# Half-angle weights for one head group per batch in hyperbolic self-attention, with PSUM evacuations and two key copies moved to VectorE

## What was changed

Group 3 of every batch but the last is computed with half the angle: cosh(d/2) = sqrt(1 + y/2) goes to Zr, sinh(d/2) = sqrt(y/2) replaces y in Y, POOL adds them as before, Ln is taken without the 1, and Exp with -2. DVE's squares of heads 12 to 15 of these batches are not made. ACT makes two roots for the group, the second behind a semaphore (`cosh_rdy`) of the first. Heads 5 and 7 go the way of the others, factor and excess on DVE, and `evacuate` is gone from ACT. Items 0 and 1 of every batch are copied by DVE, with a semaphore of its own (`s_tdve`), after the excess of head 3 of the batch before; the first batch's before the loop. DVE makes the factors of heads 4 and 5, and of 6 and 7, in pairs.

```diff
--- before.py
+++ after.py
@@ -228,19 +228,19 @@
         FEATS = 11
         FEATS_OF = {"UK": 4, "GK": 6, "UQ": 10, "GQ": 11}
         ITEMS_OF = {"UK": 2, "GK": 4, "UQ": 6, "GQ": 7}
-        EVAC = (5, 7)
 
         def u_count(n):
 
             return u_full[n % 2], 2 * (n // 2) + 2
 
-        def d_count(n):
-
-            return sum(m % H in EVAC for m in range(n + 1))
-
-        def g_count(n):
-
-            return n + 1 - d_count(n)
+        ITEMS_DVE = (0, 1)
+        s_tdve = sem("s_tdve")
+
+        def s_emptied(b, n):
+
+            on_dve = n in ITEMS_DVE
+            mine = [m for m in range(STI) if (m in ITEMS_DVE) == on_dve]
+            return (s_tdve if on_dve else s_tused), b * len(mine) + mine.index(n) + 1
 
         topS.close()
 
@@ -424,6 +424,16 @@
 
             return (ops[:, :, :].rearrange("p a n -> p (a n)"), bps[:, :])[t % 2]
 
+        cosh_rdy = sem("cosh_rdy")
+
+        def halved(b, g):
+
+            return g == G - 1 and b < B - 1
+
+        def z_count(b, g):
+
+            return 2 * (G - 1) * b + 2 * (g + 1)
+
         block = ctx.enter_context(nc.Block())
 
         @block.sync
@@ -746,7 +756,7 @@
                     return
                 p = b % 2
                 act.wait_ge(s_tfull, b * STI + n + 1)
-                if n == 0:
+                if n == 2:
                     wait(act, y_rdy, H * (b - 1))
                 src = tps[n % 2]
                 if S_ITEMS[n] == "GQ":
@@ -756,23 +766,22 @@
                     j = int(S_ITEMS[n][2])
                     act.copy(dst[:, p, j:j + 2, :], src[:, :].rearrange("p (g n) -> p g n", g=2)).then_inc(s_tused, 1)
 
-            def evacuate(b, h):
-
-                if not 0 <= b < B:
-                    return
-                n = b * H + h
-                act.wait_ge(*u_count(n))
-                wait(act, y_rdy, n - FR + 1)
-                act.activation(FB[:, n % FR], slot[n % 2][:, 0, :], ACT.Relu).then_inc(d_rdy, 1)
-
             def root(b, g):
 
                 if not 0 <= b < B:
                     return
                 k = G * b + g
                 v = Zr[:, R * k % ZR:R * k % ZR + R, :]
-                act.wait_ge(z_rdy, 2 * k + 2)
-                act.activation(v, v, ACT.Sqrt).then_inc(root_rdy, 1)
+                if halved(b, g):
+                    y = Y[:, R * k % YR:R * k % YR + R, :]
+                    act.wait_ge(y_rdy, R * k + R)
+                    wait(act, f_rdy, R * k - ZR + R)
+                    act.activation(v, y, ACT.Sqrt, scale=0.5, bias=1.0).then_inc(cosh_rdy, 1)
+                    act.wait_ge(cosh_rdy, b + 1)
+                    act.activation(y, y, ACT.Sqrt, scale=0.5).then_inc(root_rdy, 1)
+                else:
+                    act.wait_ge(z_rdy, z_count(b, g))
+                    act.activation(v, v, ACT.Sqrt).then_inc(root_rdy, 1)
 
             def log(b, g):
 
@@ -781,7 +790,7 @@
                 k = G * b + g
                 v = Y[:, R * k % YR:R * k % YR + R, :]
                 act.wait_ge(f_rdy, R * k + R)
-                act.activation(v, v, ACT.Ln, bias=1.0).then_inc(ln_rdy, 1)
+                act.activation(v, v, ACT.Ln, bias=0.0 if halved(b, g) else 1.0).then_inc(ln_rdy, 1)
 
             def exponential(b, g):
 
@@ -790,7 +799,7 @@
                 k = G * b + g
                 v = Y[:, R * k % YR:R * k % YR + R, :]
                 act.wait_ge(ln_rdy, k + 1)
-                act.activation(v, v, ACT.Exp, scale=-1.0).then_inc(w_rdy, 1)
+                act.activation(v, v, ACT.Exp, scale=-2.0 if halved(b, g) else -1.0).then_inc(w_rdy, 1)
 
             def out_copy(b, q):
 
@@ -877,18 +886,14 @@
                     act.preload_act_table_set("sqrt_and_others")
                 root(b, 2)
                 out_copy(b - 1, 1)
-                item_copy(b + 2, 0)
-                item_copy(b + 2, 1)
                 root(b, 3)
                 if 0 <= b < B:
                     act.preload_act_table_set("natural_log_exp_and_others")
                 log(b, 1)
                 if b == B - 1:
                     inverse_root_x(0)
-                evacuate(b + 1, 5)
                 exponential(b, 1)
                 log(b, 2)
-                evacuate(b + 1, 7)
                 exponential(b, 2)
                 item_copy(b + 2, 2)
                 if 0 <= b < B - 1:
@@ -992,7 +997,8 @@
                     return
                 what = S_ITEMS[n]
                 pe.wait_ge(s_feat, b * FEATS + FEATS_OF[what[0:2]])
-                wait(pe, s_tused, b * STI + max(n - 1, 0))
+                if n >= 2 or b:
+                    pe.wait_ge(*(s_emptied(b, n - 2) if n >= 2 else s_emptied(b - 1, STI - 1 - n)))
                 dst = tps[n % 2]
                 if what == "GQ":
                     parts = [(0, tt, GQ[:, tt].rearrange("p h f -> p (h f)")) for tt in range(TN)]
@@ -1011,7 +1017,8 @@
                 n, p = b * H + h, b % 2
                 g, r, rg, v = h // R, 32 * (h % R), 32 * (h // R), h % R
                 if h == 0:
-                    pe.wait_ge(s_tused, (b + 1) * STI)
+                    pe.wait_ge(*s_emptied(b, STI - 1))
+                    pe.wait_ge(*s_emptied(b, 1))
                 wait(pe, y_rdy, n - 1)
                 for kt in range(TN):
                     ins = pe.matmul(slot[n % 2][:, 0, kt * N:(kt + 1) * N], UKT[r:r + 32, p, g, kt * P:(kt + 1) * P],
@@ -1226,7 +1233,7 @@
                     if b == B - 1 and h in (6, 7):
                         if h == 6:
                             pe.wait_ge(wx_in, 16 * 8)
-                            pe.wait_ge(s_tused, B * STI)
+                            pe.wait_ge(*s_emptied(B - 1, STI - 1))
                         item(("kv0", "kv1")[h - 6], 0)
                     if h == 8:
                         turn_back(b - 2)
@@ -1437,19 +1444,23 @@
 
                 if n % R == 0:
                     wait(dve, pv_full, n - YR + R)
-                if n % H in EVAC:
-                    dve.wait_ge(*u_count(n))
-                    dve.wait_ge(d_rdy, d_count(n))
-                    dve.scalar_tensor_tensor(out=Y[:, n % YR], in0=slot[n % 2][:, 1, :], scalar=2.0 / DENOM_MIN,
-                                             in1=FB[:, n % FR], op0=ALU.min, op1=ALU.mult).then_inc(y_rdy, 1)
-                else:
-                    dve.wait_ge(g_rdy, g_count(n))
-                    dve.scalar_tensor_tensor(out=Y[:, n % YR], in0=slot[n % 2][:, 0, :], scalar=0.0,
-                                             in1=FB[:, n % FR], op0=ALU.max, op1=ALU.mult).then_inc(y_rdy, 1)
+                dve.wait_ge(g_rdy, n + 1)
+                dve.scalar_tensor_tensor(out=Y[:, n % YR], in0=slot[n % 2][:, 0, :], scalar=0.0,
+                                         in1=FB[:, n % FR], op0=ALU.max, op1=ALU.mult).then_inc(y_rdy, 1)
+
+            def item_copy(b, n):
+
+                if b >= B:
+                    return
+                p = b % 2
+                dve.wait_ge(s_tfull, b * STI + n + 1)
+                wait(dve, y_rdy, H * (b - 1))
+                dve.tensor_copy(UKT[:, p, 2 * n:2 * n + 2, :],
+                                tps[n % 2][:, :].rearrange("p (g n) -> p g n", g=2)).then_inc(s_tdve, 1)
 
             def square(b, h):
 
-                if not 0 <= b < B:
+                if not 0 <= b < B or halved(b, h // R):
                     return
                 n = b * H + h
                 dve.wait_ge(y_rdy, n + 2)
@@ -1675,6 +1686,8 @@
                 dve.wait_ge(t_full, T_AT[f"k{j}", 0] + 1)
                 dve.tensor_copy(KFT[:, 0, j, :], t_bank(f"k{j}", 0)).then_inc(t_dve, 1)
 
+            item_copy(0, 0)
+            item_copy(0, 1)
             for b in range(B):
                 square(b - 1, 14)
                 factor(b, 0, 1)
@@ -1683,16 +1696,18 @@
                 excess(b, 2)
                 factor(b, 3)
                 excess(b, 3)
-                factor(b, 4)
+                item_copy(b + 1, 0)
+                item_copy(b + 1, 1)
+                factor(b, 4, 5)
                 square(b, 0)
                 excess(b, 4, 5)
                 square(b, 2)
-                factor(b, 6)
-                excess(b, 6)
+                factor(b, 6, 7)
+                excess(b, 6, 7)
                 s_back_at(b - 2, 0)
                 square(b, 4)
                 factor(b, 8)
-                excess(b, 7, 8)
+                excess(b, 8)
                 square(b, 6)
                 factor(b, 9, 10)
                 excess(b, 9, 10)
```

## The computation

```python
q_norm_sq = jnp.sum(q * q, axis=-1, keepdims=True)
k_norm_sq = jnp.sum(k * k, axis=-1)[:, :, None, :]
qk = jnp.einsum('bhnd,bhmd->bhnm', q, k)
diff_sq = jnp.maximum(q_norm_sq + k_norm_sq - 2.0 * qk, 0.0)
denom = jnp.maximum((1.0 - CURV * q_norm_sq) * (1.0 - CURV * k_norm_sq), 1e-06)
cosh_arg = jnp.maximum(1.0 + 2.0 * CURV * diff_sq / denom, 1.0)
distance = jnp.where(cosh_arg > 1.0, jnp.arccosh(jnp.maximum(cosh_arg, 1.0 + 1e-12)), 0.0)
attn = jax.nn.softmax(-distance, axis=-1)
out = jnp.einsum('bhnm,bhmd->bhnd', attn, v)
```

## Where the time went without the edit

| | us |
|---|---|
| median of 3 runs | 886.62 |
| the three runs | 892.05, 886.62, 886.38 |
| the profiled execution, its own time | 891.15 |
| its span, first to last instruction | 889.1 |
| self-attention: first factor to the end of the last square, about | 62.34 to 338.70 |

### Profiler output for the unedited kernel

One profiled execution on the slowest core, in us unless ns is written; L12 is line 12 of the kernel. 1 busy time (PEld: TensorE's weight loads), 2 busy tenths in 40 slices (PEclk: granted clock), 3 DMA queues, 4 the chain that ended last, 5 costly groups with the idle time before them and its releaser, 6 DMA issues.

```text
span 889.1 us, 16678 instructions
## 1 busy us (share of the span) xinstructions
PE 710.9 (80%) x5484; PEld 471.4 (53%) x5484; DVE 670.4 (75%) x1642; ACT 579.5 (65%) x770; POOL 489.4 (55%) x578
## 2 busy tenths in 40 slices
PE   3335668787787787999999999999980799999970
PEld 2134346455464464444544444444430799999970
DVE  4669999999999998788789888888444355555534
ACT  2525899899999988145675766766641477777740
POOL 2225786877977885415043464553557266666660
PEclk9855555565565555569999999999995799999995
DMA  9970000000000200050230110000005122222219
GB/s 295 336 244 0 1 1 1 1 0 1 1 1 1 72 1 1 1 191 3 86 99 25 32 32 21 23 14 14 25 25 190 46 82 77 83 74 83 74 54 236
DMA packets 63011, 56.62 MB, mean 64 GB/s; under 512 B 9712, under 2 KB 57200, under 8 KB 62800
## 3 DMA queue, kind: packets, MB, share of 16 engines
q1 hardware_dynamic: 53648, 43.04, 16.7%
q0 software_dynamic: 5056, 10.43, 3.5%
q10 hardware_dynamic: 4224, 2.10, 1.0%
HBM read 25.97 MB, written 29.57 MB: 62 GB/s over the span
## 4 chain that ended last, share of the span: by engine, by line
PE 58%; DVE 22%; issue 9%; POOL 4%; DMA 3%; ACT 2%; ACTq 1%; DVEq 0%; SPq 0%; POOLq 0%
PE ops L1204 7%; PE slot L1309 7%; PE slot L1180 5%; PE slot L1017 5%; DVE S_YZ L1458 4%; PE bps L1322 4%; DVE S_FB L1429 4%; PE ops L1322 4%; PE slot L1188 4%; DVE S_YZ L1447 3%; PE bps L1054 3%; PE tps L1166 3%; DVE X_junk L1488 3%; PE ops L1040 2%; POOL rows L689 2%
## 5 line engine op out<-in xcount | busy, mean ns | idle before, releaser
L571 POOL TENSOR_TENSOR S_YZ<-S_YZ 128x512 f32<-128x512 f32 x128 | 189.4, 1516 | 60.1 <-ACT S_YZ L775 59.9
L826 ACT ACTIVATE B_W<-slot 128x1024 f32<-128x1024 f32 x128 | 131.2, 1026 | 92.0 <-PE slot L1188 92.0
L1488 DVE CUSTOM_DVE_ANT_0 X_junk<-tps,X_MB 128x512 bf16<-128x512 f32 x240 | 156.2, 688 | 32.2 <-PE tps L1166 31.3
L723 POOL DMA_INDIRECT picks<-F_ROUT,F_GOAL x94 | 104.8, 1115 | 72.5 <-DVE F_ROUT L1823 54.4
L1017 PE MATMUL slot<-S_UQT,S_UKT 32*128 32x256 f32 x256 | 81.4, 471 | 64.1 <-DVE S_YZ L1447 62.8
L1458 DVE SCALAR_TENSOR_TENSOR S_YZ<-S_YZ 128x1024 f32<-128x1024 f32 x64 | 109.0, 1722 | 0.0
L1017 PEld LDWEIGHTS slot<-S_UQT,S_UKT 32*128 32x128 f32 x256 | 54.9, 295 | 92.8 <-DVE S_YZ L1447 74.5
L689 POOL DMA_INDIRECT rows<-B_ROW,B_IDX x64 | 63.0, 985 | 48.6 <-DVE B_ROW L1559 28.3
L1429 DVE TENSOR_SCALAR S_FB<-slot 128x512 f32<-128x512 f32 x112 | 74.8, 684 | 17.2 <-PE slot L1021 16.4
L1021 PE MATMUL slot<-S_GQT,S_GKT 32*128 32x256 f32 x256 | 82.5, 440 | 0.0
L1166 PE MATMUL tps<-X_KFT,X_QFT 24*128 24x512 f32 x240 | 79.4, 520 | 3.4 <-DVE X_MX L1488 1.1
(11 more groups left out here) (289 smaller groups left out, 1596.7 us busy)
## 6 DMA issues: line engine op xcount, KB each, us to landing
rows<-S_blank SPq DMA_DIRECT2D x17, 1040.0 KB, 12.4
F_RIN<-rows SPq DMA_DIRECT2D x47, 130.0 KB, 2.1
B_W<-w1T SPq DMA_DIRECT2D x16, 256.0 KB, 4.4
F_W<-w2T SPq DMA_DIRECT2D x16, 256.0 KB, 5.0
X_CT<-ctxT SPq DMA_DIRECT2D x8, 256.0 KB, 4.6
B_W<-picks SPq DMA_DIRECT2D x8, 256.0 KB, 8.6
B_W<-picks ACTq DMA_DIRECT2D x8, 256.0 KB, 8.8
picks<-F_ROUT,F_GOAL POOLq DMA_INDIRECT x94
```

The lines of the kernel that those rows point to most:

```text
L571: g.tensor_tensor(Y[:, n % YR], Y[:, n % YR], Zr[:, n % ZR], ALU.add).then_inc(f_rdy, 1)
L723: g.indirect_dma_start(out=picks[:, :], out_offset=bass.IndirectOffsetOnAxis(ap=GOAL[:, s, i:i + 1], axis=0), in_=ROUT[:, s, i, :], in_off ...
L826: act.activation(W[:, at:at + 2, 2 * j:2 * j + 2, :].rearrange("p h t n -> p h (t n)"), E_BANKS[k % 2][:, :, :], ACT.Exp, scale=SCALE).the ...
L1488: dve.tensor_tensor_reduce(out=junk[:, i, :], in0=bank, in1=MB[:, c % 2, t, :], scale=1.0, scalar=-3.0e38, op0=ALU.add, op1=ALU.max, accum ...
```

## Timing with the edit

The kernel now needs 0.56% less time.

| | before | after |
|---|---|---|
| median, us | 887.18 (16 runs, 885.15 to 892.05) | 882.59 (16 runs, 878.13 to 887.91) |
| ratio, 95% interval | | 0.9944 [0.9925, 0.9962] |
| the profiled execution, its own time (span) | 891.15 (889.1) | 879.52 (877.8) |
| self-attention in it, first factor to last square | 62.34 to 338.70 | 62.60 to 331.80 |

Faster by 0.56%, 4.6 us by the medians: in the direction that was forecast, inside the forecast's range (872.5 to 887.0), and about half of its size (9.3).

What follows compares the result with a forecast made beforehand. DVE was taken as the bound of self-attention, ACT as the floor: six middle batches save 9.0 us, the first 1.5, the last loses 1.2, together -9.3, from 886.62 to 877.3 us; 8-in-10 range 872.5 to 887.0.

Steps and rivals of the forecast that it cites:

- What bounds the kernel: Self-attention's six middle batches: DVE, busy 199.13 of 207.33 us, is the bound; ACT follows 13.5 us below.
- ACT's sum of 196.2: ACT's work in six middle batches after the change, up from 193.8; the floor, so at most 11.1 us can go.
- DVE, part by part: DVE per batch: squares -4.1, factors +1.2, key copies +1.2, waits +0.2, sum -1.5; ends -2.4 and +0.7.
- self-wait, score waits: DVE per batch: head 8 standing alone and PE delivering heads 4 to 7 in pairs cost 0.2, between 0 and 0.33.
- 1.13 if it meets no add and 2.27 if it meets one at its start: Cost in us of the one square left at a batch's end on DVE; the middle, 1.7, was taken.
- DVE can move up to 4.5 us ahead of ACT, so I charge nothing: Batch head: ACT's exponential permits DVE's next batch at 263.6 instead of 268.17, so no wait was charged.
- if PE kept its place: Batch head: with PE's first score still behind two products, about 0.6 of the saving would become a DVE wait.
- First and last batch: Self-attention's end batches: first 1.5 us shorter; last 1.2 longer, from two more factors with all squares kept.
- ACT and PE give half of it back: Rival, chance 0.15: PE's in-order queue, with key items waiting for ACT's copies, costs DVE 4.0 in six batches; 881.3.
- The rise of the granted clock: PE's clock rising as PE waits less; gave 0.04 of the half-given-back case's chance to faster.
- The lock time comes back: Rival, chance 0.17: other squares meet POOL's adds instead, only bare work counts, +0.34 a batch; 889.9.
- The idle window closes: Slower rival, chance 0.08: squares of heads 4 to 9 fall among POOL's adds, three more waits of 1.14 a batch; 897.8.

Runs made afterwards that it cites:

- e5: Changed kernel with POOL's adds of groups 0 to 2 cut to 8 of 512 columns; 870.84 us, ratio 0.9835 to the kernel before.
- e6: Changed kernel with each of POOL's adds in a group waiting for the one before it; 876.60 us, ratio 0.9892 to the kernel before.
- e7: Changed kernel with PE's group 3 product moved behind head 3, ACT's copy of it behind group 3's root (not in last batch); 875.14 us, ratio 0.9893.
- e1: Changed kernel with the square of heads 10 and 11 moved before the batch's last factor and excess; 882.81 us, ratio 0.9965 to the kernel before.
- e4: Changed kernel without the half-angle group, evacuations and key copies still on DVE; 900.75 us, ratio 1.0175 to the kernel before.
- e3: Kernel before with the half-angle group alone, evacuations and key copies staying on ACT; 882.74 us, ratio 0.9943 to the kernel before.
- e8: Changed kernel with the square of heads 10 and 11 made earlier and PE's group 3 product moved behind head 3; 878.87 us, ratio 0.9909.
- e2: Changed kernel with the last batch's group 3 at half the angle too; 880.04 us, ratio 0.9932 to the kernel before.
- e9: Changed kernel with waits between POOL's adds and PE's group 3 product moved behind head 3; 873.60 us, ratio 0.9826 to the kernel before.
- e10: Changed kernel with waits between POOL's adds, group 3 product moved behind head 3, and last batch halved too; 872.11 us, ratio 0.9798.
- e11: Kernel before with only the wait between POOL's adds added; 883.34 us, ratio 0.9931 to the kernel before.
- e12: Kernel before with half-angle weights and the wait between POOL's adds, evacuations and key copies on ACT; 880.49 us, ratio 0.9907.

## Afterwards

### Why the prediction was right or wrong

*What bounds the kernel.* Right that DVE was the bound and that its row of three squares was the place; right that ACT's work is the floor. ACT's sum of 196.2 came out as 195.3 of work in after, and the six of e5, e6 and e7 took 198.1, 195.9 and 194.9. The roots took 1.91, from the first to the second 1.95: the duration 1.92 and the self-wait of 0.1 held.

*DVE, part by part, six batches.* The terms against what they measured:

| term | forecast | measured |
|---|---|---|
| squares | 6 x -4.1 = -24.6 | -21.5 (82.74 to 61.27) |
| factors of heads 5 and 7 | +7.2 | +7.2 (56.15 to 63.34 on the factor's line) |
| two key copies | +7.2 | +7.2 (twelve at 0.6: 98.19 to 99.39 is two) |
| self-wait, score waits | +1.2 | +2.5 (time without work 8.20 to 10.70) |
| sum | -9.0 | -4.6 (-4.76 in the windows) |

The moved copies cost their bare 0.60 each from start to start, though all twelve ran among POOL's adds, as forecast.

*The step that failed* is the bound of the remaining square: "1.13 if it meets no add and 2.27 if it meets one at its start". Its upper end assumed that a waiting square is served when the add that it met ends. Three of six took 3.8, so the six lone squares took 14.9 us instead of the 10.2 that 1.7 each would make; 4.7 more; the squares as a whole missed by 3.1, so the others got 1.6 cheaper. The second miss is the sentence "DVE can move up to 4.5 us ahead of ACT, so I charge nothing". The products at the batch head wait not only for ACT's exponential: they stand on PE behind scores that wait for DVE's own excess of heads 12 and 13, and the score behind them comes 7.6 to 8.0 after that excess. From 11.06 in before the way could shorten by 3.1 to 3.4 at most, where 4.1 was taken; "if PE kept its place" was the case that held. PE's queue costs DVE 1.1 to 1.7 where the square is short. Either miss hides the other: with a long square DVE is too late to wait for PE, and e1, which cured the squares alone, gained nothing. The miss of the six is both: 3.1 of squares and 1.3 of waiting time.

*First and last batch.* First: -2.18 for -1.5; its lone square paid nothing for the add that it met (91.59 to 92.72 is 1.13), where 1.7 was taken. Last: -0.22 for +1.2; two factors more were made, its squares met fewer adds, and DVE's busy time is the same (34.35 and 34.28). Both came out better than forecast by where squares fell among adds, which nothing in the prediction said: luck, 2.1 us of it.

*Medians.* The forecast was made against one profiled execution whose own time, 891.15, is near the top of the runs of before. By stage windows 7.2 came for 9.3; by medians 4.6 for 9.3.

*The rivals.* "ACT and PE give half of it back" (881.3) is the closest in time and in mechanism: the slack between DVE and ACT went and PE's in-order queue costs DVE waits; but they are at the first score behind two products, not at key items. The rise of the granted clock that the chances name for this case did not come: it was 0.57 in the six before and 0.53 after. "The lock time comes back" had the right resource and the wrong place: squares in the middle of a batch did not get dearer (without the lone ones the rest cost 1.6 less than was taken). By the Trainium skill's advice to use both engines for evacuation (TensorEngine Tiling (Array Packing), "PSUM Bottleneck") taking evacuations off ScalarE should cost; the trace agrees where DVE is the bound (e4 against before, +1.75%) and not where ScalarE is (e3 and after, 0.9943 and 0.9944). "The idle window closes" did not happen: the squares of heads 4 and 6 took 1.21 to 1.22 in all six batches of after.

### What to carry to other kernels

When an engine shares a lock with a stream of another engine, bound its wait by the stream's whole run, not by one instruction of it, and look for a cheap wait inside the stream that lets the other in: here two lines on an engine that was not the bound were worth about as much as the change. Before calling an in-order queue free, ask which of your own instructions its chain starts from; that chain moves with you and sets a floor (here 7.6 to 8.0 us). When two engines stand within 3% of each other, price each removed instruction against the next limit, and expect a cure of one to show as a wait on another until both are cured. Compare stage windows as well as medians: 4 us of the difference between two profiled runs lay in code that was the same.

### What was not expected of the hardware

A VectorE instruction with two SBUF inputs can be passed over by several GpSimd instructions that stand behind the one it met. Three squares of after took 3.86, 3.86 and 3.85 us, one of e8 4.74, one of e3 7.70, one of e4 3.87 and two of e2 3.86 and 7.41, against 1.22 bare; each was served when GpSimd's run without gaps ended. The Trainium skill (SBUF — State Buffer, "Who interferes with whom") says that issue order decides who blocks; the trace agrees for the square that came 0.02 after an add. It does not for these eight: each began before two or more adds that were still served ahead of it, and their waits of 2.6 to 6.5 are longer than one add of 1.24. Other squares of after that met an add with 0.26 to 0.45 to go were served at its end, at extra costs of 0.13 to 0.31. What tells the two kinds apart was not found, and no run tested it. It is not the phase alone: a square of after that met an add with 0.32 to go (at 314.98) was served at its end, and e8's (100.97) and one of e1 (101.25) both came 0.07 after the start of an add, where the first took 4.74 and the second 2.28. With a wait between the adds no square of e6, e9, e10, e11 or e12 took over 2.4 us.
